# Layer one's normalisation, features and scatters placed between the last pairs of layer zero, and a sort placed later in one piece

**Profiler page.** The page is one execution under the profiler, slowest core; times in us unless marked ns, Lnnn a source line. Parts: engine busy times, 40 slices in busy tenths (PEclk is TensorE's granted clock), DMA queues, the critical chain, the costliest instruction groups (busy, mean ns, idle before and its releaser), DMA issues. The chain is left out here.

```text
span 8544.2 us, 116040 instructions
## 1 busy us (share of the span) xinstructions
PE 4712.5 (55%) x15988; PEld 3542.8 (41%) x15989; DVE 5219.1 (61%) x18938; ACT 1141.0 (13%) x3796; POOL 6276.5 (73%) x6562
## 2 busy tenths in 40 slices
PE   3555656644655655676633654654654654654655
PEld 2334444433444444453412443443443443443444
DVE  7777687577587577563643654654654554654568
ACT  2000000000000000000011311311311311311314
POOL 6767777777777777777477777777777777777774
PEclk6566766666666566665655555555555555555555
DMA  4211222222222222222232222222222222222222
GB/s 139 52 49 50 52 55 52 53 55 52 53 54 52 53 52 52 53 53 53 63 80 55 55 56 55 55 56 55 55 56 55 55 56 55 55 56 55 54 68 71
DMA packets 329430, 491.81 MB, mean 58 GB/s; under 512 B 113470, under 2 KB 225423, under 8 KB 328827
## 3 DMA queue, kind: packets, MB, share of 16 engines
q0 software_dynamic: 206400, 419.72, 21.1%
q1 hardware_dynamic: 83368, 49.02, 2.1%
q10 hardware_dynamic: 39314, 19.61, 0.8%
HBM read 456.73 MB, written 31.19 MB: 57 GB/s over the span
## 5 line engine op out<-in xcount | busy, mean ns | idle before, releaser
L457 POOL DMA_INDIRECT ring<-yt,gidx x3125 | 2996.2, 959 | 1001.3 <-issue 425.0
L1498 POOL DMA_INDIRECT ring<-hx,gidx x3125 | 2963.1, 948 | 955.7 <-issue 756.2
L965 PE MATMUL ps_bank<-ring,oh 128*128 x7808 | 2199.2, 424 | 1373.3 <-DVE oh L752 982.0
L965 PEld LDWEIGHTS ps_bank<-ring,oh 128*128 128x128 f32 x7808 | 1664.5, 272 | 1912.9 <-issue 1849.6
L1682 PE MATMUL ps_a<-ring,oh 128*128 x6444 | 2002.8, 490 | 356.4 <-DVE oh L1935 206.3
L1682 PEld LDWEIGHTS ps_a<-ring,oh 128*128 128x128 f32 x6444 | 1595.0, 308 | 764.3 <-issue 587.9
L752 DVE TENSOR_SCALAR oh<-iota_row,dloc 128x128 f32<-128x128 f32 x3904 | 1168.4, 300 | 621.5 <-issue 545.6
L759 DVE TENSOR_TENSOR y<-y,ps_bank 128x128 f32 x3904 | 1121.6, 287 | 614.6 <-PE ps_bank L965 518.7
L1942 DVE SCALAR_TENSOR_TENSOR acc<-acc,fade,ps_a 128x130 f32 x3152 | 1102.8, 350 | 152.7 <-PE ps_a L1682 21.0
L1935 DVE TENSOR_SCALAR oh<-iota_row,dloc 128x128 f32<-128x128 f32 x3222 | 999.3, 310 | 275.0 <-PE ps_a L1682 226.6
L1557 ACT ACTIVATE ring<-ring,wcol 128x129 f32<-128x129 f32 x3125 | 918.3, 389 | 0.8
(11 more groups left out here) (283 smaller groups left out, 2174.7 us busy)
## 6 DMA issues: line engine op xcount, KB each, us to landing
ring<-yt,gidx POOLq DMA_INDIRECT x3125
ring<-hx,gidx POOLq DMA_INDIRECT x3125
xs<-in_x SPq DMA_DIRECT2D x48, 256.0 KB
hx<-hxs ACTq DMA_DIRECT2D x25, 260.0 KB, 3.2
ring<-hx SPq DMA_DIRECT2D x25, 260.0 KB, 3.1
yt<-y SPq DMA_DIRECT2D x25, 256.0 KB, 2.6
x_dram<-x ACTq DMA_DIRECT2D x25, 256.0 KB
ring<-x_dram SPq DMA_DIRECT2D x25, 256.0 KB, 6.0
```

Of the source, the lines that this page charges most:

```text
L457: pool.indirect_dma_start(ring[:, c % RING0, :], None, yt, bass.IndirectOffsetOnAxis(gidx[:, k % 2, at:at + 1], 0)).then_inc(s_get[c % LAN ...
L965: pe.matmul(ps_a[u % BUF0][:, :], oh[:, u % BUF0, :], ring[:, bass.ds(slot, 1), :].rearrange("p o f -> p (o f)"), start=True, stop=True).t ...
L1498: pool.indirect_dma_start(ring[:, (c + OFF) % RING, :], None, hx, bass.IndirectOffsetOnAxis(gidx[:, t % 2, r:r + 1], 0)).then_inc(s_gath[c ...
```

**Starting point.**

| what | value |
|---|---|
| median of 3 runs | 8536.61 us (8528.9 to 8536.65) |
| the profiled execution's own time | 8545.95 us |
| its span | 8544.2 us |
| POOL busy, whole span | 6276.5 us (73%) |
| DVE busy | 5219.1 us (61%) |
| PE busy | 4712.5 us (55%) |
| L457 POOL gather of layer zero, x3125 | 959 ns each |
| L752 DVE one-hot of a pair | 300 ns each |
| L759 DVE addition of a pair | 287 ns each |
| L1251 DVE statistics of a block, L1255 their union | 278 ns, 157 ns |
| L1152, L1153, L1154, L1142 ACT copies of a step | 587, 172, 184, 567 ns |
| L1137 ACT square root of a step | 297 ns |
| PE, DVE, POOL busy in 500 to 600 us | 39.76, 76.26, 57.61 us |
| PE, DVE, POOL busy in 4050 to 4100 us | 30.94, 19.70, 37.81 us |
| PE, DVE, POOL busy in 4150 to 4200 us | 39.88, 37.56, 0.28 us |

**Task.**

```python
# layer 0: GCN
xl  = x @ W0 + b0
out = segment_sum(norm[:, None] * xl[col], row, num_segments=N)   # norm = dis[row] * dis[col], with self loops
x1  = layernorm(x + out)
# layer 1: graph attention, first steps
h   = x1 @ W1
a_s, a_d = h @ att_src, h @ att_dst
# then a softmax over the edges of each node, a weighted sum of h[src], and layernorm(x1 + ...)
```

**Modification.** In the last piece of layer zero, the pairs from about index 432 on are written out instead of looped, and behind each from index 439 (READY) to the last, 533, stands a call `settle`, which does what falls due of the normalisation of earlier steps; what is left follows the last pair. The block of its own is gone, and so are the ten padding pairs of that piece. The tiles of the normalisation lie in the ring's slots that no later gather uses. ScalarE now scales `y` by `dis` (`weigh`) and normalises; VectorE did both before. SyncE stores x1 and hx; ScalarE did before. GpSimd's scatters are as before, each behind its step's copy, but 98 of them, without the two padding blocks. Apart from this, the ten sort parts that stand in the second piece (index 1, for the third) begin after ten bodies of 16 pairs in place of three and stand closer together; they end where they ended before. In the diff below the first part is the cuts, then come GpSimd, ScalarE, VectorE's `settle` and TensorE's `settle`; j is the pair's index less READY.

```diff
-        CUTS = [[1 + (INC[k] // U0 - 1) * 4 * w // (5 * EXTRAS) for w in range(EXTRAS + 1)] + [INC[k] // U0]
-                for k in range(len(sizes))]
+        LATER = [k == 1 for k in range(len(sizes))]
+        CUTS = [[1 + (INC[k] // U0 - 1) * (LATER[k] * EXTRAS + (4 - LATER[k]) * w) // (5 * EXTRAS)
+                 for w in range(EXTRAS + 1)] + [INC[k] // U0] for k in range(len(sizes))]
+        for cuts in CUTS:
+            cuts[0] = 1
...
+            READY = COLS + STEP - 2
...
+                    for b in range(NB):
+                        pool.wait_ge(s_hxc, b // STEP + 1)
+                        after(pool, s_spot[b % LANES], 16 * (b // LANES))
+                        pool.nop(nofuse=True)
+                        pool.indirect_dma_start(place, bass.IndirectOffsetOnAxis(place_at[:, b:b + 1], 0),
+                                                node2[:, b, :], None).then_inc(s_spot[b % LANES], 16)
...
+                    def weigh(s):
+                        act.wait_ge(s_acc0, IBASE[LASTP] + min(PAIRS, READY + STEP * s + 1))
+                        for b in range(s * STEP, (s + 1) * STEP):
+                            last = nc.scalar.activation(y[:, b * P:(b + 1) * P], y[:, b * P:(b + 1) * P], ACT.Copy,
+                                                        scale=dis[:, b:b + 1])
+                        last.then_inc(s_ysc, 1)
...
+                    def normalise(s):
+                        act.wait_ge(s_nm0, s + 1)
+                        for q in range(STEP):
+                            b = s * STEP + q
+                            nc.scalar.activation(xr[:, xbuf(s), q, :], xr[:, xbuf(s), q, :], ACT.Identity,
+                                                 scale=ri[:, b:b + 1], bias=nm0[:, b:b + 1]).then_inc(s_x1n, 1)
...
+                    for s in range(STEPS + 4):
+                        if s >= 4:
+                            straight(s - 4)
+                        if s < STEPS:
+                            weigh(s)
+                        if 2 <= s < STEPS + 2:
+                            root_of(s - 2)
+                        if 3 <= s < STEPS + 3:
+                            normalise(s - 3)
+                        if s >= 4:
+                            rows(s - 4)
...
+                    def settle(j):
...
+                        s, q = j // STEP - 1, j % STEP
+                        if 0 <= s < STEPS and q == 0:
+                            own = xr[:, xbuf(s), :, :]
+                            dve.wait_ge(s_ysc, s + 1)
...
+                            nc.vector.tensor_tensor(own, own, y[:, s * STEP * P:(s + 1) * STEP * P].rearrange(
+                                "p (q f) -> p q f", f=D), ALU.add).then_inc(s_res, 1)
+                        b = j - 5
...
+                            nc.vector.bn_stats(stats[:, b // STEP % 2, b % STEP, :], xr[:, xbuf(b // STEP), b % STEP, :]
+                                               ).then_inc(s_st, 1)
+                        b = j - 6
...
+                            nc.vector.bn_aggr(mv[:, b, :], stats[:, b // STEP % 2, b % STEP, :]).then_inc(s_ag, 1)
+                        s = j // STEP - 3
...
+                                nc.vector.reciprocal(ri[:, at], rt[:, at]).then_inc(s_ri, 1)
...
+                    def settle(j):
+                        s = j // STEP - 4
+                        if 0 <= s < STEPS and j % STEP == 1:
+                            pe.wait_ge(s_x1n, STEP * (s + 1))
+                            after(pe, s_x1tc, s - 1)
+                            for q in range(STEP):
+                                t = pe.transpose(ps_x1t[s % 2][:, q * P:(q + 1) * P], xr[:, xbuf(s), q, :], ident[:, :])
+                            t.then_inc(s_x1t, 1)
+                        if 0 <= s < STEPS and j % STEP == 3:
+                            pe.wait_ge(s_x1tc, s + 1)
+                            pe.wait_ge(s_wcat, 2)
+                            after(pe, s_hxc, s)
+                            for q in range(STEP):
+                                m = pe.matmul(ps_h[q // 2][:, q % 2 * HX:q % 2 * HX + HX], x1T[:, s % 2, q * P:(q + 1) * P],
+                                              wcat, start=True, stop=True)
+                            m.then_inc(s_h, 1)
```

More of the change, by code:

```diff
@@ L267, in build @@
         s_acc0 = sem("s_acc0")
+        s_xres = sems("s_xres_", 8)
+        s_wl = sems("s_wl_", 3)
+        s_wt = sem("s_wt")
+        s_wtc = sem("s_wtc")
+        s_wa = sem("s_wa")
+        s_wcat = sem("s_wcat")
+        s_blank = sem("s_blank")
+        s_ysc = sem("s_ysc")
+        s_res = sem("s_res")
+        s_st = sem("s_st")
+        s_ag = sem("s_ag")
+        s_rt = sem("s_rt")
+        s_ri = sem("s_ri")
+        s_nm0 = sem("s_nm0")
+        s_x1n = sem("s_x1n")
+        s_x1t = sem("s_x1t")
+        s_x1tc = sem("s_x1tc")
+        s_h = sem("s_h")
+        s_hxc = sem("s_hxc")
+        s_outh = sems("s_outh", 3)
+        s_outx = sems("s_outx", 8)
+        s_spot = sems("s_spot_", LANES)
         with ExitStack() as ph:
@@ L326, in build, with room0, xbuf @@
             ps_t = psum("ps_turn", [P, WIDE], F32, ph)
-            ps_d = psum("ps_dloc", [P, 512], F32, ph)
             ps_sl = psum("ps_slot", [P, 512], F32, ph)
-            ps_bl = psum("ps_block", [P, 512], F32, ph)
+            ps_two = psum("ps_two", [P, 2, 512], F32, ph)
+            ps_d, ps_bl = ps_two[:, 0, :], ps_two[:, 1, :]
+            LASTP = len(PIECES) - 1
+            C0, COLS = PIECES[LASTP][0], PIECES[LASTP][1]
+            PAIRS = COLS + NB - 1
+            READY = COLS + STEP - 2
+            assert PAIRS <= INC[LASTP]
+            gone0 = ET % RING0
+            spare0 = ring[:, gone0:RING0, :].rearrange("p s f -> p (s f)")
+            taken0 = 0
+            def room0(words):
+                nonlocal taken0
+                taken0 += words
+                return spare0[:, taken0 - words:taken0]
+            w1_sb, w1t, att, wcat = room0(D), room0(D), room0(2), room0(D + 2)
+            xr = room0(9 * STEP * D).rearrange("p (k q f) -> p k q f", k=9, f=D)
+            x1T = room0(2 * STEP * P).rearrange("p (k c) -> p k c", k=2)
+            hxs = room0(3 * STEP * HX).rearrange("p (k q f) -> p k q f", k=3, f=HX)
+            stats = room0(2 * STEP * 6).rearrange("p (k q f) -> p k q f", k=2, f=6)
+            mv = room0(2 * NC).rearrange("p (b f) -> p b f", f=2)
+            rt, ri, nm0, eps = room0(NC), room0(NC), room0(NC), room0(1)
+            LATE0 = consumed(ET - RING0 + (taken0 - 1) // D)
+            assert taken0 <= (RING0 - gone0) * D and LATE0 <= IBASE[LASTP] + READY
+            ps_x1t = [ps_t, ps_sl]
+            ps_h = [ps_d, ps_bl]
+            def xbuf(s):
+                return 8 if s == STEPS - 1 else s % 8
             def buf(k, i):
@@ L423, in _, with again @@
                         piece(k)
+                    def again(s):
+                        b = xbuf(s)
+                        if s == STEPS - 1:
+                            q = TAIL // P
+                            sp.wait_ge(s_blank, 1)
+                            if q:
+                                sp.dma_start(xr[:, b, 0:q, :], x[N - TAIL:N - TAIL + q * P, :].rearrange(
+                                    "(q p) f -> p q f", p=P)).then_inc(s_xres[s % 8], 16)
+                            sp.dma_start(xr[0:TAIL - q * P, b, q, :], x[N - TAIL + q * P:N, :]).then_inc(s_xres[s % 8], 16)
+                        else:
+                            after(sp, s_x1t, s - 7)
+                            after(sp, s_outx[s % 8], 16 * (s // 8))
+                            sp.dma_start(xr[:, b, :, :], step_rows(x, s)).then_inc(s_xres[s % 8], 16)
+                    sp.wait_ge(s_mm0, LATE0)
+                    sp.dma_start(w1_sb, w1).then_inc(s_wl[0], 16)
+                    sp.dma_start(att[:, 0:1], att_src.rearrange("(p o) -> p o", o=1)).then_inc(s_wl[1], 16)
+                    sp.dma_start(att[:, 1:2], att_dst.rearrange("(p o) -> p o", o=1)).then_inc(s_wl[2], 16)
+                    for s in range(4):
+                        again(s)
+                    for s in range(STEPS + 1):
+                        if s + 4 < STEPS:
+                            again(s + 4)
+                        if s < STEPS:
+                            sp.wait_ge(s_x1n, STEP * (s + 1))
+                            sp.dma_start(step_rows(x1_dram, s), xr[:, xbuf(s), :, :]).then_inc(s_outx[s % 8], 16)
+                        if s >= 1:
+                            sp.wait_ge(s_hxc, s)
+                            sp.dma_start(step_rows(hx, s - 1), hxs[:, (s - 1) % 3, :, :]).then_inc(s_outh[(s - 1) % 3], 16)
+                    for k in range(8):
+                        sp.wait_ge(s_outx[k], 16 * len(range(k, STEPS, 8)))
+                    for k in range(3):
+                        sp.wait_ge(s_outh[k], 16 * len(range(k, STEPS, 3)))
                 @block.gpsimd
@@ L459, in _ @@
                                                     ).then_inc(s_get[c % LANES], 16)
```

(123 more changed lines are left out.)

171 lines of the change are left out of this document (removed).

**After the run.** The edit saved 1.2% of the run time.

The changed kernel takes 8433.92 us (median of 4 runs, 8432.83 to 8437.14) against 8534.32 us (8528.9 to 8536.65) for the kernel before: ratio 0.9884, 95% interval 0.9867 to 0.9901, or 100.4 us less. The profiled execution of before took 8545.95 us, 11.6 us over the median, that of after 8433.42 us, close to its own; so the two traces differ by 112.5 us. Some 4 us of this lie in layer zero beyond its stalls, and 6 us in layer one, which the change does not touch (from its first gather to the end of the span 4160.3 us before, 4153.9 after).

A forecast was written before the change was run, and what follows sets the result against it. Layer zero was taken as paced by GpSimd's row gathers, one every 1.25 us. From 8536.6 us, 33 for the stall and net 55 for the tail (61 less 6 given back) came off: 8448 us, range 8425 to 8480.

The forecast's parts named there:

- The direction: Whole kernel: faster by over 0.2% at chance 0.94, within 0.2% at 0.03, slower at 0.03.
- the two places: GpSimd in layer zero: waits in the second piece, 30 to 35 us off; idle behind the last gather, net 55 off.
- The stall of the gathers: Second piece: of GpSimd's 71.7 us of waits about 35 is real stall; 30 to 35 us come off, 33 summed.
- the pairs do not catch up: Second piece: with 112 more pairs ahead, pairs were claimed to catch up with landings before its first reused slots are asked for.
- the growth of the lag: Second piece, sort parts closer: lag of pairs behind gathers grows by some 40, within room of about 94 pairs.
- The start of the scatters: End of layer zero: first scatter about 24 us behind the last gather in place of 85, saving 61 us.
- 6 us given back: Layer zero's tail: engines come close to GpSimd's rate and in-order queues waiting for each other lose 6 us, net 55.
- The estimates for a step of four blocks: Layer zero's tail: GpSimd 5.1 to 5.3 us, TensorE about 5, VectorE 4.4, ScalarE about 4.2.
- the groups of TensorE and VectorE that the prediction names for it: Profile rows 3, cited for GpSimd's 5.1 to 5.3 us per step of four blocks and VectorE's 0.7 for the sum.
- The ways to the slow side: Tail lock step plus gathers stalled by closer sort parts: about 8560 us; slower given chance 0.03.
- a lock step of the four engines: Layer zero's tail: four engines lock step at over 1 us lost per pair; part of the about 8560 us case.
- The other half of the slow side: Second piece: closer sort parts stall the gathers by as much as before or more; part of the about 8560 us case.

**Why the prediction was right.**

**The direction and the two places were right.** The kernel was forecast at 8448 us (range 8425 to 8480) and takes 8434, 100 us less than before. The main cause is that GpSimd, which issues the gathers one after another and paces layer zero, stands idle for less time at two places: behind a full ring not at all, behind its last gather 24.9 us in place of 85.9. Placing the sort later saves about 34 us, starting the scatters before the pairs end saves about 66 us: with the sort put back alone the kernel took 8468.6 us, with the later sort alone in the old kernel 8501.1 us against 8535.2, and the two savings add up to 100.7.

**The stall of the gathers: 33 us forecast, 34 measured.** In the old kernel a gather could not start three times because the ring of 192 slots was full, for 24.5, 4.3 and 6.7 us; with the later sort these waits are gone. The sum was rightly read as time in excess of the ordinary 0.3 us gap, and rightly counted in full: behind the last of them no gather of the old kernel's layer zero waits longer than 0.3 us, so nothing makes the loss up.

**But one step behind it was wrong: the pairs do not catch up.** The prediction let the pairs reach the landings before the gathers ask for the first slots that the second piece has filled. That would leave room for about 94 pairs of lag, and it expected the lag to grow by some 40. By the code's own sums the gather of column c then waits until c + 18 pairs are done (its slot's last content is 192 columns older; the first piece counts 240 pairs and each piece 98 blocks), and the pairs may run up to c + 112; the difference is the 94. These are the changed kernel's matmuls of the pairs (two for a pair), and under them GpSimd's gathers, from 100 us to three moments:

```profile
100.00:571.00 471.00, 190.58 (x716) 151.34 (x716) 0.63 0.27 69
100.00:600.00 500.00, 210.36 (x795) 167.15 (x795) 0.63 0.26 68
100.00:750.00 650.00, 253.38 (x961) 200.57 (x961) 0.62 0.25 65
```

```profile
100.00:571.00 471.00, 307.36 (x320) 0.63 0.27 69
100.00:600.00 500.00, 329.36 (x343) 0.63 0.26 68
100.00:750.00 650.00, 443.71 (x460) 0.62 0.25 65
```

At 571 us 320 gathers have started. The next is the first that asks for a slot of this piece; it needs 338 pairs, and 358 are there: 20 to spare, and 74 short of the some 432 that were possible. At 600 us the next needs 361, and 397 are there, of the 400 that stand ahead of the first sort part: 36 to spare. Then four sort parts of VectorE keep TensorE from the pairs, as its rows show in the brackets:

```profile
624.74 8.58 PE L1171 MATMUL ps_bank<-ring,oh 128*128 x32 [23.26 <-DMA ring<-yt,gidx]
668.96 1.65 PE L1171 MATMUL ps_bank<-ring,oh 128*128 x6 [23.02 <-DVE y L908]
702.41 8.27 PE L1171 MATMUL ps_bank<-ring,oh 128*128 x32 [23.27 <-DVE oh L901]
749.89 4.20 PE L1171 MATMUL ps_bank<-ring,oh 128*128 x16 [26.48 <-DVE oh L901]
```

Up to 750 us 117 gathers follow, but only 83 pairs. The next gather needs 478 pairs, and 480 are there: 2 to spare. The 464th gather, at 754.10 us, needs the 481st pair, the first behind the fourth sort part, which was done at about 750.7 us. Had that part ended 3.4 us later, the gather would have waited. So the growth of the lag was judged about right, 34 from 600 us on against some 40; the room that it grew into was 36 pairs and not 94. In two other kernels with the same later sort TensorE came back from this part at 754.5 and 755.8 us, and this same gather waited 0.6 and 2.6 us. The start of the sort was moved by just enough, and that the stall vanished whole is in part luck.

**The start of the scatters: 61 us forecast, 61 measured.** From the last gather to the first scatter 85.9 us became 24.9. The prediction had about 20 pairs with insertions near 1 us each. The pairs' matmuls in that stretch are these, two for a pair:

```profile
4109.41:4134.32 24.91, 17.57 (x59) 13.53 (x58) 0.53 0.12 32
```

That is some 29 pairs at about 0.85 us each: more pairs, each shorter, and that the product fits so closely is partly luck. With every call of the normalisation put behind the last pair the first scatter came after 77.8 us, and the whole kernel took 8494.5 us; with them 48 pairs later, 8466.9 us. Overlap with the pairs is therefore what pays: 55.6 us of the 66.2 by which the gap between the layers shrank. Of the rest some 8 us lie before the first scatter, among them ten padding pairs (an estimate of 6 us, at 0.62 us each), and 4 us in the scatters, of which there are two fewer; the turnover behind them takes 1.3 us back. What the new division of work alone is worth was not separated.

**The term that was mis-sized: 6 us given back to engines that wait for each other.** Nothing was given back. The scatters took 125.5 us in place of 132.2; two fewer account for 2.6 us, the rest is 1.294 in place of 1.335 us for each. Behind the first, GpSimd never waited for ScalarE's copy again. GpSimd's own busy time accounts for most of the difference: 103.0 us for 100 scatters before, 96.9 us for 98 now. Why the mean fell from 1030 to 989 ns is not shown. The estimates for a step of four blocks, about 5 us of TensorE and 4.4 us of VectorE, were too high: from 4134 to 4211 us a step takes 4.2 us (the last of ScalarE's copies for a step starts at 4137.6 us in the first of 18 steps and at 4209.6 us in the last), in which TensorE is busy for 2.8 us and VectorE for 3.5. ScalarE is busy almost without a break, as its estimate of 4.2 us had it. GpSimd needs 5.1 us for four scatters; that figure rests on the timeline of the scatters and not on the groups of TensorE and VectorE that the prediction names for it.

In the same stretch TensorE's granted clock is 1.00, the upper of its two levels, 2.4 GHz. The old stage, without the pairs, shows a mixture of the two levels:

```profile
4260.00:4300.00 40.00, 24.38 (x108) 19.79 (x108) 33.52 (x136) 13.70 (x47) 30.93 (x30) 0.63 0.72 184
```

Its feature matmuls took 406 ns where they now take 322. The Trainium skill states that the gate knows two states, 1.2 and 2.4 GHz, and that activity of the array releases the upper one ("TensorE: Matmul & The Clock Gate", section "What's actually happening"). The trace agrees in the levels: 1.00 in this stretch, 0.50 from 4235 to 4260 us, when TensorE does nothing. But with the calls behind the last pair it stayed at 0.50 over 111 us, of which TensorE was busy 75.4; at 1.00 it was busy 51.0 of 77. What kept it low there the runs do not show. A step took 4.7 us in that kernel. That is still less than GpSimd's 5.1, so GpSimd's pace hides what the clock is worth; no run changed the clock alone.

The turnover from the last scatter to layer one's first gather grew, 16.5 to 17.9 us, and took 1.4 back.

**The sum.** 33 for the stall + 61 for the earlier start - 6 given back = 88 us was forecast. Measured by the traces: 34 for the stall, 61 for the start, 6.7 for the scatters' own stretch, less 1.4, together 100.

**The ways to the slow side did not come.** The forecast named a lock step of the four engines. With 48 of the pairs taken out from beside the normalisation the scatters stretched over 126.5 us, with all of them taken out over 128.2, against 125.5: the pairs do not hold them back. The Trainium skill says that for DMAs issued from GpSimd a core of that engine computes the descriptors in software ("DMA: Bandwidth & Descriptors", section "SWDGE vs HWDGE vs iDMA"). The trace agrees in so far as each scatter keeps GpSimd itself busy: 0.97 us at the median, with 0.30 us of gap, whether the other engines are full or, as from 4235 us on, idle. Eight of the 98 took longer and held the next one back to more than 1.3 us; none of the last thirty did. The other half of the slow side, sort parts that stall the gathers when they stand closer, came within two pairs, or 3.4 us, of happening.

**What to carry to other kernels.**

When one engine issues everything in order, add up only its own idle time: each stall behind a full ring and each stretch before its next kind of work comes off one for one, and the two kinds add. Work that must follow a last load can go between the final items as soon as the first results are known to be complete, and it costs nothing while the other engines stay under the issuer's pace. When a burst of side work is moved in time, count items done and items issued at the worst moment, in one stretch from the start, and do not look at the longest wait alone: here a kernel without a stall was two pairs, or 3.4 us, away from one.

**What the runs showed that was not expected.**

- The ring was full to within two pairs at 750 us in a kernel whose longest wait there reads 0.3 us; kernels that differ from it only from about 4100 us on showed 0.6 and 2.6 us at the same gather. A list of waits does not show how near a stall is.
- With the features between the pairs TensorE's granted clock was 1.00 over 77 us, though TensorE still waited up to 1.3 us between matmuls; the old stage had 0.57 to 0.63. With the same calls behind the last pair it was 0.50 over 111 us, and the feature matmuls took 444 ns in place of 322.
- GpSimd was busy 2996.2 and 2963.1 us with the gathers of the two layers in the profiled execution of before, and 2991.9 and 2958.3 us in that of after: 9.1 us more for the same 6250 gathers, 1.5 ns for each. That execution of before lay 11.6 us above its median. The runs do not show where the longer gathers come from.
- With the early sort put back the kernel took 8462.2 us once and 8468.4 to 8473.1 in three more executions, a spread of 11 us; beside it the kernel before, which has the early sort too, spread over 7 us, the three kernels with the later sort that were run with it over 2 to 5, and the changed kernel over 4. The first of its three stalls was 19.2 us in the profiled, fastest one, and 24.5 us in the trace of the old kernel. That it is the stalls that vary is likely by this and not shown, as each kernel has one trace.
